# Expert choice in row and column tiles with its expert sums on GpSimd, and a recurrence whose injections cover eight steps and whose waits are gathered

## The chip, the cores and the metric

The program runs on one core of a Trainium2 chip. The metric is the device time of one execution in microseconds. A core has a TensorE (PE in the profile; its weight loads stand apart as PEld), a VectorE (DVE), a ScalarE (ACT), a GpSimd (POOL) and a SyncE (SP), which issues DMAs here. Each engine works through its own list of instructions in order. They meet through semaphores: an instruction, or a register instruction in front of it, waits until a counter has reached a value.

## What is computed

The tensor x (8 batches, 64 channels, 56 x 56 tokens, float32) passes through five stages, all in float32. The change is in the third and the fourth. In the fifth, the loaded rows of the recurrence are only added in another order of columns.

```python
h = tok(x)                                   # window attention
h = h + time_mix(layernorm(h))
h = h + ffn(layernorm(h))                    # expert choice
h = h + rnn(layernorm(h))                    # two-layer recurrence over 3136 tokens
h = h + moe(layernorm(h))                    # expert pairs, top 2 of 8
# ffn, per token:
H = gelu(x @ W1 + b1)                        # 64 -> 256
p = softmax(H @ Wg + bg); e = argmax(p)      # 8 experts
out = p[e] * (H @ Wd[e] + bd[e])             # 256 -> 64
# rnn, per layer and token t (layer 1 reads the states of layer 0):
s[t] = tanh(in[t] @ W_ih.T + b_ih + b_hh + s[t-1] @ W_hh.T)   # 256 wide
out = s_layer1 @ fc_w.T + fc_b
```

## The kernel before, in words

The hidden state stays in SBUF as 28 blocks of 112 tokens by 8 batches of 64 channels. Every engine's list is written by hand. `pipeline(engine, [(lag, stage), ...])` emits the stages of one round in the given order; a stage with lag 2 works on the block that is two behind.

**Expert choice** (`expert_choice`), per block: TensorE turns the normed block (`turn`) and computes the hidden layer (`hid`, L768: every one of four matmuls multiplies 128 rows by a weight whose other half is zero). Then come the gate logits (`gate`, L796, 64 columns of which 56 are zero) and eight expert matmuls of 512 columns (`experts`, L783). VectorE chooses the expert (`choose`, `make_gates`). For each batch it multiplies the expert outputs by the gates (`weigh`, L904) and adds the eight experts with a strided reduction (L897). GpSimd does a part of two layer norms (L139, L170, L174). The block that the recurrence will read is turned in two halves on 64 partitions (`turn_rnn`, L806, `copy_rnn`, L845) and stored to the DRAM tensor `normed_turned`.

**Recurrence** (`recurrence`): 392 rounds of 8 steps. Layer 1 runs 8 steps behind layer 0. The pre-activations of four steps of one layer stand in one PSUM bank (`sums`, two banks per layer, "sides"). In each step TensorE adds the product of the state of layer 0 and its weights (`recur(0, s)`, 16 matmuls of 128 x 32 by 8 columns; the trace shows each float32 matmul as two LDWEIGHTS and MATMUL pairs, so 32 pairs). ScalarE takes the tanh (L1147) into `h[0]`. The same follows for layer 1. Between the steps TensorE injects what does not depend on the last step, for four steps ahead: `inject_x` (w_x times the loaded x, the step with k = 0) and `inject_state` (w_up times `h[0]`, k = 1 and 2); each time 8 matmuls of 32 columns, 16 pairs. VectorE writes the bias into the side of layer 1 beforehand (`set_bias`, L1123), copies `h[1]` to `late` (L1135) and adds the output bias to `p_fc` (`add_bias`, L1118). Step 3 of a round holds `outputs`, the output matmuls of the former round. SyncE loads x for four steps (L980, two halves of a buffer with a semaphore each) and stores `fc` of the round before last (L985):

```python
sp.wait_ge(summed[0], loop * STEP_LOOP + 2)
load(part0, 1)
if former:
    store(loop - 2)
sp.wait_ge(summed[0], loop * STEP_LOOP + (GROUP + 2))
load(part1, 0)
```

The loop's counter stands in a register, so that a wait in a loop needs register instructions ahead of it.

Of the kernel before, what the change touches and what calls it, by code (L numbers as in the profile page):

```python
# [41 lines left out]
GROUP = 4  # L42
# [647 lines left out]
def expert_choice(nc, hidden, ident, bank, d, xt):  # L690
# [5 lines left out]
    with ExitStack() as ctx:  # L696
# [3 lines left out]
        w1 = [sb(f"w1_{which}", [PW, HID]) for which in ("even", "odd")]  # L700
        b1 = sb("b1", [128, KH])
        w_gate = sb("w_gate", [128, KH, B * EXPERTS])
# [10 lines left out]
        weighted = [sb(f"weighted{p}", [TB, EXPERTS, C]) for p in range(2)]  # L713
        chosen = sb("chosen", [TB, BC])
        xT_rnn = [sb(f"xT_rnn{p}", [C, TB, B]) for p in range(2)]
# [3 lines left out]
        rnn_turned, rnn_copied = sem("rnn_turned"), sem("rnn_copied")  # L719
        stored = [sem(f"stored{p}") for p in range(2)]  # L720
        (loaded, zeroed, turned, turned_copied, h_mm, h_ready, gate_mm, chain, shift_done, exp_done, gates_ready,
         gates_turned, gates_copied, expert_mm, weighted_ready, chosen_ready, bias_mm, added) = (sem(n) for n in (
            "loaded", "zeroed", "turned", "turned_copied", "h_mm", "h_ready", "gate_mm", "chain", "shift_done",
            "exp_done", "gates_ready", "gates_turned", "gates_copied", "expert_mm", "weighted_ready",
            "chosen_ready", "bias_mm", "added"))
# [7 lines left out]
        def _(sp):  # L733
            for t, n in ((w1[0], "ffn_w1_even"), (w1[1], "ffn_w1_odd"), (b1, "ffn_b1"), (w_gate, "ffn_w_gate"),
                         (w_down, "ffn_w_down"), (b_down, "ffn_b_down")):
                sp.dma_start(t[:], d[n]).then_inc(loaded, 16)
# [3 lines left out]
            def store(i, par):  # L740
                sp.wait_ge(rnn_copied, i * 2 + 2)
                sp.dma_start(block_cols(xt, i, TB * B), xT_rnn[par][:].rearrange("c t b -> c (t b)"))\
                  .then_inc(stored[par], 16)
# [6 lines left out]
        def _(pe):  # L750
# [10 lines left out]
            def hid(i, par):  # L761
                if is_first(i):
                    pe.wait_ge(loaded, 8 * 16)
                pe.wait_ge(turned_copied, i + 1)
                for n in range(2 * KH):
                    m, side = n // 2, n % 2
                    wait_count(pe, h_ready, i, 2 * KH, n - 1)
                    pe.matmul(p_h[n % 2][:, 0:HALF_TOK], w1[side][:, m * 128:(m + 1) * 128], xT[par][:],  # L768
                              start=True, stop=True).then_inc(h_mm, 1)
# [7 lines left out]
            def experts(i, par):  # L777
                for b in range(B):
                    if b == B // 2:
                        turn_gates(i, par)  # L780
# [4 lines left out]
                    mm.then_inc(expert_mm, 1)  # L785
                pe.wait_ge(gates_copied, i + 1)
# [3 lines left out]
            def gate(i, par):  # L790

                pe.wait_ge(h_ready, i * 2 * KH + 2 * KH)
                wait_former(pe, shift_done, i, ago=1)
                for b in range(B):
                    for m in range(KH):
                        mm = pe.matmul(p_gate[0:TB, b * EXPERTS:(b + B) * EXPERTS], tokens_of(par, m, b),  # L796
                                       w_gate[:, m], start=(m == 0), stop=(m == KH - 1))
                mm.then_inc(gate_mm, 1)

            def turn_rnn(i, par, half):  # L800

                pe.wait_ge(norm_rnn.xn_ready, i + 1)
                wait_count(pe, rnn_copied, i, 2, half)
                for b in range(B // 2):
                    at = (half * B // 2 + b) * C
                    mm = pe.matmul(p_rnn[0:C, b * TB:(b + 1) * TB], norm_rnn.xn[:, par, at:at + C], ident[0:TB, 0:TB],  # L806
                                   start=True, stop=True)
                mm.then_inc(rnn_turned, 1)

            pipeline(pe, [(1, hid), (2, experts), (3, lambda i, par: turn_rnn(i, par, 0)), (1, gate), (0, turn),  # L810
                          (3, lambda i, par: turn_rnn(i, par, 1))], NBLK)

        @block.scalar
        def _(act):
            def copy_turned(i, par):
                act.wait_ge(turned, i + 1)
                wait_former(act, h_mm, i, 2 * KH)
                act.activation(xT[par][:], p_x[:, 0:HALF_TOK], ACT.Copy).then_inc(turned_copied, 1)

            def gelu(i, par):  # L820
                if is_first(i):
                    act.wait_ge(loaded, 8 * 16)
                wait_former(act, expert_mm, i, B)
                for n in range(2 * KH):
# [718 lines left out]
```

## Time and profile before

| | us |
|---|---|
| three runs, median | 4908.9 (4906.9 to 4910.9) |
| profiled execution, its own time | 4902.62 |
| its span, first to last instruction | 4900.8 |
| expert choice, about | 822 to 1597 |
| recurrence, about | 1597 to 4220 |
| expert pairs, about | 4220 to 4900 |
| mean granted TensorE clock | 0.968 of full |

The stage limits are read from the first and last instructions of the stages' tiles. A PE row counts a matmul from its start to its modelled end, so that overlapping matmuls make PE look busy while little is streamed. Register, branch and semaphore instructions are not counted as busy, and idle time is given with the instruction that ended it.

### The profile page before, as it was taken

Reading aid. Unit: us, or ns where it says so; the run is one execution under the profiler, and the core shown is the slowest. Engines: PE = TensorE matmul, PEld = TensorE weight load, DVE = VectorE, ACT = ScalarE, POOL = GpSimd, SP = SyncE. Lnnn points to the kernel's source line nnn. Section 1 sums busy time; section 2 is a strip of 40 time slices with the busy share of each in tenths; the row PEclk is TensorE's granted clock in tenths of the full one; section 3 lists DMA queues with packets and bytes.
Section 4 is the critical chain, followed back from the end, with each engine's and each line's share of the span. In section 5 each row is a group of like instructions: output and inputs, shape, how many; then the busy total and the mean of one; then the engine's idle time right before and its main releaser. Section 6 shows DMA issues by size and latency. Waiting matters only on the chain. (4 is left out here: it accounts for less than half of the span.)

```text
span 4900.8 us, 593477 instructions
## 1 busy us (share of the span) xinstructions
PE 4510.4 (92%) x275028; PEld 3737.5 (76%) x275028; DVE 1901.7 (39%) x4639; ACT 1926.8 (39%) x7566; POOL 798.4 (16%) x624
## 2 busy tenths in 40 slices
PE   7988998999998899999999999999999999788888
PEld 6765665444444899999999999999999999655555
DVE  5755565888887111111111111111111111477776
ACT  3431111223232344444444444444444444455554
POOL 1113443222232000000000000000000000255555
PEclk9989999999999899999999999999999999888888
DMA  1110000000000000000000000000000000000000
GB/s 39 44 28 5 0 0 10 8 8 9 7 9 10 15 5 5 5 5 5 5 5 5 5 5 5 5 5 5 5 5 5 5 5 5 24 19 19 21 20 16
DMA packets 112033, 50.39 MB, mean 10 GB/s; under 512 B 100013, under 2 KB 100846, under 8 KB 111966
## 3 DMA queue, kind: packets, MB, share of 16 engines
q1 hardware_dynamic: 110222, 48.17, 4.4%
q10 hardware_dynamic: 1744, 1.28, 0.1%
q8 instruction: 48, 0.79, 0.1%
q14 instruction: 19, 0.16, 0.0%
HBM read 30.10 MB, written 19.27 MB: 10 GB/s over the span
## 5 line engine op out<-in xcount | busy, mean ns | idle before, releaser
L1022 PE MATMUL bank<-rn_h,rn_w_hh 128*32 128x8 f32 x200960 | 2409.1, 179 | 84.8 <-ACT rn_h L1147 78.0
L1022 PEld LDWEIGHTS bank<-rn_h,rn_w_hh 128*32 128x32 f32 x200960 | 2129.2, 111 | 120.0 <-ACT rn_h L1147 112.8
L1147 ACT ACTIVATE rn_h<-bank 128x16 f32<-128x16 f32 x6280 | 1157.6, 184 | 1464.2 <-PE bank L1022 1226.4
L1022 PE MATMUL bank<-rn_h,rn_w_up 128*32 128x32 f32 x25120 | 598.8, 201 | 0.0
L1135 DVE COPY rn_late<-rn_h 128x64 f32<-128x64 f32 x784 | 146.1, 186 | 1094.4 <-ACT rn_h L1147 1094.4
L1118 DVE TENSOR_TENSOR rn_fc<-bank,rn_fc_bias 64x64 f32<-64x64 f32 x393 | 85.2, 217 | 1205.5 <-PE bank L1050 1205.5
L1022 PEld LDWEIGHTS bank<-rn_h,rn_w_up 128*32 128x32 f32 x25120 | 433.7, 110 | 4.8
L164 POOL MEMSET n_minus_half<- 112x8 f32 x4 | 0.4, 105 | 2674.2 <-POOLq L946 2630.6
L783 PE MATMUL bank<-ec_w_down,ec_hT 128*112 128x512 f32 x896 | 403.4, 598 | 30.1 <-DVE ec_weighted L904 30.1
L783 PEld LDWEIGHTS bank<-ec_w_down,ec_hT 128*112 128x112 f32 x896 | 153.9, 177 | 251.8 <-issue 194.0
L1305 ACT ACTIVATE ep_m_hT<-bank,ep_m_b 128x448 f32<-128x448 f32 x448 | 250.2, 634 | 121.1 <-PE bank L1243 120.8
L1257 PEld LDWEIGHTS bank<-ep_m_w,ep_m_hT 128*48 128x48 f32 (+1 forms) x7168 | 220.9, 130 | 54.8 <-DVE ep_m_weighted L1388 31.3
L1022 PE MATMUL bank<-rn_rnn_x,rn_w_x 128*32 128x32 f32 x12592 | 261.7, 201 | 0.0
L139 POOL TENSOR_TENSOR n_squares<-n_centred 112x512 f32<-112x512 f32 x112 | 116.6, 1041 | 834.9 <-DVE n_centred L132 834.9
L1243 PE MATMUL bank<-ep_xT,ep_m_w 64*128 64x448 f32 x896 | 247.0, 666 | 0.8
L1257 PE MATMUL bank<-ep_m_w,ep_m_hT 128*48 128x64 f32 (+1 forms) x7168 | 236.1, 223 | 0.0
L1419 POOL TENSOR_TENSOR ep_acc<-ep_acc,ep_m_weighted 112x512 f32<-112x512 f32 x168 | 222.0, 1322 | 63.5 <-DVE ep_m_weighted L1388 55.7
L897 DVE TENSOR_REDUCE ec_chosen<-ec_weighted 112x64 f32<-112x512 f32 x224 | 226.8, 1023 | 0.0
L1388 DVE TENSOR_TENSOR ep_m_weighted<-bank,ep_m_gates 112x512 f32<-112x512 f32 x224 | 147.3, 687 | 158.6 <-PE bank L1257 148.2
L170 POOL TENSOR_TENSOR n_rstd<-n_rstd,n_minus_half 112x8 f32<-112x8 f32 x112 | 184.1, 1644 | 14.5 <-DVE n_rstd L148 9.1
L1022 PEld LDWEIGHTS bank<-rn_rnn_x,rn_w_x 128*32 128x32 f32 x12592 | 178.1, 111 | 0.1
L1123 DVE TENSOR_TENSOR bank<-rn_rnn_bias 128x64 f32<-128x64 f32 x786 | 175.1, 223 | 3.4 <-PE bank L1077 3.4
(184 smaller groups left out, 4577.9 us busy)
## 6 DMA issues: line engine op xcount, KB each, us to landing
rn_rnn_x<-normed_turned SPq DMA_DIRECT2D x787, 8.0 KB, 1.9
wa_x<-in_x SPq DMA_DIRECT2D x28, 448.0 KB, 4.5
normed_turned<-ec_xT_rnn SPq DMA_DIRECT2D x28, 224.0 KB, 2.7
rnn_out<-rn_fc SPq DMA_DIRECT2D x392, 16.0 KB
ep_rnn<-rnn_out SPq DMA_DIRECT2D x28, 224.0 KB, 2.7
out<-ep_result SPq DMA_DIRECT2D x28, 224.0 KB, 2.3
ec_w_down<-in_ffn_w_down SPq DMA_DIRECT2D x1, 512.0 KB, 3.8
rn_w_hh<-in_rnn_w_hh SPq DMA_DIRECT2D x2, 256.0 KB, 2.9
```

The lines of the kernel that those rows point to most:

```text
L170: pool.tensor_tensor(self.rstd[:, par], self.rstd[:, par], self.minus_half[:], ALU.pow)\
L783: mm = pe.matmul(p_e[b % 2][0:TB, :], tokens_of(par, m, b), w_down[:, m], start=(m == 0), stop=(m == KH - 1))
L897: dve.tensor_reduce(chosen[:, b * C:(b + 1) * C], weighted[b % 2][:].rearrange("p e c -> p c e"), X, ALU.add).then_inc(chosen_ready, 1)
L1022: return pe.matmul(dst.rearrange("p t b -> p (t b)"), weights, moving, start=start, stop=False, skip_group_check=True, tile_position=(0, Q ...
L1123: dve.tensor_tensor(sums[1][side].rearrange("p j t b -> p j (t b)"), term(0), term(1), ALU.add)\
L1135: dve.tensor_copy(late[:, :, part], h[1][:, :, part]).then_inc(copied, 1)
L1147: act.activation(h[layer][:, :, s % STEP_LOOP], sums[layer][s // GROUP % 2][:, :, s % GROUP], ACT.Tanh)\
L1243: mm = pe.matmul(p_h[e % 2 * 2 + side][:, 0:HALF_TOK], w1[rows, e], xT[par][rows], start=True, stop=True, tile_position=(side * C, 0))
L1257: mm = pe.matmul(p_y[(par + e) % 2][lo:hi, b * C:(b + 1) * C], hT[e % 4][:, b % 2, at + lo:at + hi], w2[:, e * C:(e + 1) * C], start=True, ...
L1305: act.activation(hT[e % 4][:, side], p_h[e % 2 * 2 + side][:, 0:HALF_TOK], ACT.Gelu, bias=b1[:, e:e + 1]).then_inc(h_ready, 1)
L1388: dve.tensor_tensor(by_batch(weighted[e % 4][:]), by_batch(p_y[(par + e) % 2][0:TB, :]), gates[par][:, e::EXPERTS].unsqueeze(2).broadcast_ ...
L1419: pool.tensor_tensor(acc[par][:], acc[par][:] if e > 1 else weighted[0][:], weighted[e % 4][:], ALU.add).then_inc(acc_ready, 1)
```

## The change

In **expert choice** `hid` uses two row tiles (64 rows each, one per half of the pair) instead of zero halves. The gate has 8 columns in two column tiles. VectorE's reduction goes: GpSimd adds the eight experts of two batches in three halvings (`fold`: 8 to 4 to 2 to 1). The turned block for the recurrence stands by pairs of batches on 128 partitions, so that it needs four transposes and one copy. The stages are put in another order on every engine. In the **recurrence** layer 1 runs 16 steps behind. An injection covers eight steps and goes to banks of its own (`terms`), in 2 + 4 portions, one a step, of 4 matmuls with 64 columns. VectorE copies each half from `terms` to `sums` (`open_x`, `open_state`) and copies `h[0]` to `early` (`keep_early`). There is one x buffer for eight steps, loaded by two DMAs. The waits of TensorE are gathered into two waits per round on `opened[1]`.

```diff
-            def turn_over(loop, part0, part1, former):
-
-                sp.wait_ge(summed[0], loop * STEP_LOOP + 2)
-                load(part0, 1)
-                if former:
-                    store(loop - 2)
-                sp.wait_ge(summed[0], loop * STEP_LOOP + (GROUP + 2))
-                load(part1, 0)
...
+            def load(group):
+                for half in range(2):
+                    sp.dma_start(x[0:C, half].rearrange("c t b -> c (t b)"),
+                                 block_cols(xt[half * C:(half + 1) * C], group, STEP_LOOP * PAIRS)).then_inc(x_loaded, 16)
+
+            def store(group):
+
+                sp.wait_ge(fc_free, group + 3)
+                sp.dma_start(rows[bass.ds(group * ROWS, ROWS)], fc[:]).then_inc(stored, 16)
...
+            with sp.Fori(1, LOOPS - 4) as m:
                 loop = sp.snap(m)
+                store(loop - 1)
+                sp.wait_ge(injected[0], loop + 4)
+                load(loop + 4)
...
+                for s in range(STEP_LOOP):
...
+                    pe.wait_ge(h_ready[0], v * STEP_LOOP + (2 * STEP_LOOP + s + 1))
+                    recur(0, s)
+                    if above:
+                        pe.wait_ge(h_ready[1], v * STEP_LOOP + (s + 1))
+                        recur(1, s)
+                    if s == 0 and above:
+                        pe.wait_ge(opened[1], v * 2 + 2)
...
+                    if s < J:
+                        inject_x(s)
...
+                    if J <= s < J + J * J and below:
+                        inject_state(s - J)
+                    if s == J + J * J - 1 and above:
+                        outputs(0)
+                    if s == J + J * J and below:
+                        pe.wait_ge(opened[1], v * 2 + 3)
+                        if above:
+                            outputs(1)
...
+            def steps(v, below, above):
+                dve.wait_ge(h_ready[0], v * STEP_LOOP + (2 * STEP_LOOP + HALF_STEPS + 1))
+                dve.wait_ge(injected[0], v + 4)
+                open_x(0)
+                if below:
+                    dve.wait_ge(injected[1], v + 2)
+                keep_early(0)
...
+                    open_state(0)
+                if above:
+                    dve.wait_ge(fc_mm, v + 1)
+                    keep_late(0)
+                    add_bias(v)
+                dve.wait_ge(h_ready[0], v * STEP_LOOP + (3 * STEP_LOOP + 1))
+                keep_early(1)
+                open_x(1)
+                if above:
+                    dve.wait_ge(h_ready[1], v * STEP_LOOP + (STEP_LOOP + 1))
+                    keep_late(1)
+                if below:
+                    dve.wait_ge(x_loaded, v * 32 + 160)
...
+                    open_state(1)
```

Expert choice, the lists of TensorE, VectorE and GpSimd and the sum of two batches:

```diff
-            pipeline(pe, [(1, hid), (2, experts), (3, lambda i, par: turn_rnn(i, par, 0)), (1, gate), (0, turn),
-                          (3, lambda i, par: turn_rnn(i, par, 1))], NBLK)
+            pipeline(pe, [(1, hid_part(0)), (2, some(0, 2)), (1, hid_part(1)), (2, some(2, 4)), (2, turn_gates),
+                          (1, gate), (2, some(4, 6)), (3, turn_rnn), (2, some(6, B)), (2, bias), (0, turn)], NBLK)
...
-                    dve.tensor_reduce(chosen[:, b * C:(b + 1) * C], weighted[b % 2][:].rearrange("p e c -> p c e"),
-                                      X, ALU.add).then_inc(chosen_ready, 1)
...
+            pipeline(dve, [(3, add_chosen), (3, settle), (3, norm_rnn.bind_centre(dve)), (2, weigh_some(0, 1)),
+                           (0, norm.bind_centre(dve)), (2, weigh_some(1, 2)), (3, norm_rnn.bind_sum(dve)),
+                           (2, weigh_some(2, 3)), (0, norm.bind_sum(dve)), (2, weigh_some(3, 4)), (1, choose),
+                           (2, weigh_some(4, 6)), (1, make_gates), (2, weigh_some(6, B)), (2, add_bias)], NBLK)
...
+                pool.wait_ge(weighted_ready, i * B + (2 * p + 2))
+                w = weighted[p % 2][:]
...
+                pool.tensor_tensor(four[:], w[:, :, 0:4], w[:, :, 4:8], ALU.add).then_inc(folded, 1)
...
+                pool.tensor_tensor(two[:], four[:, :, 0:2], four[:, :, 2:4], ALU.add).then_inc(folded, 1)
...
+            pipeline(pool, [(3, norm_rnn.bind_square(pool)), (0, norm.bind_square(pool)), (2, fold_pair(0)),
+                            (3, norm_rnn.bind_scale(pool, rnn_turned)), (2, fold_pair(1)),
+                            (0, norm.bind_scale(pool, turned)), (2, fold_pair(2)), (2, fold_pair(3))], NBLK)
```

Three places show the order in a round of the recurrence; the names behind "waits" are the semaphores that a row waits for, and `bank` is a PSUM bank. First SyncE before:

```order
L980 ISA [waits rn_summed0]
L980 DMA rn_rnn_x<-normed_turned 64x32
L984 REGISTER_ALU
L985 ISA [waits rn_fc_free]
L985 DMA rnn_out<-rn_fc 64x64
L993 REGISTER_ALU
L980 ISA [waits rn_summed0]
L980 DMA rn_rnn_x<-normed_turned 64x32
```

and SyncE now:

```order
L1009 ISA [waits rn_fc_free]
L1009 DMA rnn_out<-rn_fc 64x64
L1020 REGISTER_ALU
L1003 ISA [waits rn_injected0]
L1003 DMA rn_rnn_x<-normed_turned 64x32
L1003 ISA
L1003 DMA rn_rnn_x<-normed_turned 64x32
```

The store has moved from between the two loads to ahead of both, and its wait on `fc_free` now counts to the value that VectorE's `add_bias` of the same round sets; before it was the value of the round before. Second VectorE, whose round before was

```order
L1117 ISA [waits rn_fc_mm]
L1118 TENSOR_TENSOR rn_fc<-bank,rn_fc_bias 64x64 [waits rn_stored]
L1134 ISA
L1135 COPY rn_late<-rn_h 128x2x32 [waits rn_h_ready1]
L1123 TENSOR_TENSOR bank<-rn_rnn_bias 128x64
L1134 REGISTER_ALU
L1135 COPY rn_late<-rn_h 128x2x32 [waits rn_h_ready1]
L1123 TENSOR_TENSOR bank<-rn_rnn_bias 128x64
```

and whose second half of a round is now

```order
L1143 TENSOR_TENSOR rn_fc<-bank,rn_fc_bias 64x64 [waits rn_stored]
L1177 REGISTER_ALU
L1149 COPY rn_early<-rn_h 128x2x32 [waits rn_h_ready0]
L1152 COPY bank<-bank 128x64
L1181 REGISTER_ALU
L1146 COPY rn_late<-rn_h 128x2x32 [waits rn_h_ready1]
L1184 ISA
L1185 REGISTER_ALU [waits rn_x_loaded]
L1186 REGISTER_ALU [waits rn_opened0]
L1188 REGISTER_ALU [waits rn_staged]
L1156 TENSOR_TENSOR bank<-bank,rn_bias_sum 128x64 [waits rn_fc_free,rn_copied]
```

The wait for the loaded x has moved from TensorE to VectorE, ahead of its last addition (`open_state(1)`), and behind `add_bias` (L1143) in the same round. Third TensorE at step 0 of a round, before:

```order
L1022 MATMUL bank<-rn_h,rn_w_hh 32x8 [waits rn_h_ready1]
L1022 MATMUL bank<-rn_h,rn_w_hh 32x8 x15
L1067 ISA
L1022 MATMUL bank<-rn_rnn_x,rn_w_x 32x32 [waits rn_x_loaded1]
L1022 MATMUL bank<-rn_rnn_x,rn_w_x 32x32 x7
L1059 REGISTER_ALU
L1022 MATMUL bank<-rn_h,rn_w_hh 32x8 [waits rn_h_ready0]
```

and now:

```order
L1041 MATMUL bank<-rn_h,rn_w_hh 32x8 [waits rn_h_ready1]
L1041 MATMUL bank<-rn_h,rn_w_hh 32x8 x15
L1093 ISA
L1049 MATMUL bank<-rn_rnn_x,rn_w_x 32x64 [waits rn_opened1]
L1049 MATMUL bank<-rn_rnn_x,rn_w_x 32x64 x3
L1087 REGISTER_ALU
L1041 MATMUL bank<-rn_h,rn_w_hh 32x8 [waits rn_h_ready0]
```

The injection at step 0 has half as many matmuls and waits for `opened[1]`, that is for `open_state(1)` of the former round; the recurrent matmuls of step 1 stand behind it in TensorE's list.

## Rows read from the trace of the kernel before

**Rows 1.** Busy time of each engine in two stretches; the first line names the columns:

```profile
core 0: us, PE busy (x) PEld busy (x) DVE busy (x) ACT busy (x) POOL busy (x), PEclk, DMA share, GB/s
1080.00:1400.00 320.00, 291.24 (x1146) 148.75 (x1146) 264.80 (x456) 96.24 (x132) 88.82 (x72) 1.00 0.04 9
2000.00:3000.00 1000.00, 970.19 (x93107) 955.19 (x93108) 120.18 (x756) 445.91 (x2419) 0.00 (x0) 1.00 0.03 5
```

**Rows 2.** Output bias of the recurrence: min/median/max ns, first and last start us:

```profile
L1118 DVE TENSOR_TENSOR rn_fc<-bank,rn_fc_bias x393: 216/217/218, 1622.0 to 4217.9; 64x64 f32<-64x64 f32 x197
```

**Rows 3.** Timeline of steps (start us, us, engine, line, operation, idle before):

```profile
2502.75 0.68 PEld L1022 LDWEIGHTS bank<-rn_h,rn_w_hh 128*32 128x32 f32 x64
...
2503.71 0.63 PEld L1022 LDWEIGHTS bank<-rn_h,rn_w_hh 128*32 128x32 f32 x64 [0.28 <-ACT rn_h L1147]
...
2504.46 0.64 PEld L1022 LDWEIGHTS bank<-rn_h,rn_w_hh 128*32 128x32 f32 x64
...
2504.97 0.48 ACT L1147 ACTIVATE rn_h<-bank 128x16 f32<-128x16 f32 x2 [0.28 <-PE bank L1022]
...
2505.21 0.64 PEld L1022 LDWEIGHTS bank<-rn_h,rn_w_hh 128*32 128x32 f32 x64
```

**Rows 4.** Timeline of the same round: VectorE, and SyncE's issues of DMAs:

```profile
2500.59 0.22 DVE L1118 TENSOR_TENSOR rn_fc<-bank,rn_fc_bias 64x64 f32<-64x64 f32 x1 [3.03 <-PE bank L1050]
2500.73 0.18 DVE L1135 COPY rn_late<-rn_h 128x64 f32<-128x64 f32 x1
...
2500.83 0.22 DVE L1123 TENSOR_TENSOR bank<-rn_rnn_bias 128x64 f32<-128x64 f32 x1
...
2500.98 0.52 SPq L985 DMA_DIRECT2D rnn_out<-rn_fc  x1
...
2501.76 3.84 SPq L980 DMA_DIRECT2D rn_rnn_x<-normed_turned  x2
```

**Rows 5.** The x loads: ns of an issue (min/median/max), and us to landing:

```profile
L980 SPq DMA_DIRECT2D rn_rnn_x<-normed_turned x787: 465/473/596, 1601.9 to 4208.5; - x197
...
DMA to landing us min/median/max: 1.8/1.9/2.7
```

**Rows 6.** Timeline of TensorE at the start of the recurrence:

```profile
1606.84 0.61 PE L1022 MATMUL bank<-rn_h,rn_w_hh 128*32 128x8 f32 x32
1607.76 0.62 PE L1022 MATMUL bank<-rn_h,rn_w_hh 128*32 128x8 f32 x32 [0.30 <-ACT rn_h L1147]
...
1630.81 1.03 PE L1022 MATMUL bank<-rn_h,rn_w_hh 128*32 128x8 f32 x64
...
1631.88 0.85 PE L1022 MATMUL bank<-rn_h,rn_w_hh 128*32 128x8 f32 x64
```

**Rows 7.** Stretches as in rows 1: start of the recurrence, then expert pairs:

```profile
1605.60:1632.00 26.40, 18.41 (x1125) 16.88 (x1128) 1.16 (x7) 5.08 (x28) 0.00 (x0) 0.50 0.03 6
4352.40:4355.80 3.40, 1.22 (x5) 0.68 (x6) 2.98 (x10) 0.00 (x0) 3.32 (x4) 1.00 0.00 0
4355.80:4362.60 6.80, 5.08 (x31) 2.36 (x29) 2.74 (x3) 2.65 (x6) 1.93 (x2) 0.50 0.00 0
```

**Rows 8.** Expert choice, 1080 to 1400 us, by form: busy us, mean ns, idle:

```profile
L897 DVE TENSOR_REDUCE ec_chosen<-ec_weighted 112x64 f32<-112x512 f32 x96 | 97.2, 1023 | 0.0
...
L796 PE MATMUL bank<-ec_w_gate,ec_hT 128*112 128x64 f32 x378 | 39.9, 264 | 0.0
...
L768 PE MATMUL bank<-ec_xT,ec_w_even 128*128 128x448 f32 x48 | 24.5, 591 | 15.8 <-ACT ec_hT L826 15.8
...
L806 PE MATMUL bank<-identity,n_xn 112*64 112x112 f32 x192 | 23.5, 265 | 0.0
...
L768 PE MATMUL bank<-ec_xT,ec_w_odd 128*128 128x448 f32 x48 | 22.0, 539 | 0.0
...
L917 DVE TENSOR_TENSOR hidden<-hidden,ec_chosen 112x512 f32 x12 | 8.3, 692 | 0.4
```

**Rows 9.** Expert pairs, 4400 to 4800 us, the same columns:

```profile
L1243 PE MATMUL bank<-ep_xT,ep_m_w 64*128 64x448 f32 x535 | 150.1, 676 | 0.4
...
L1419 POOL TENSOR_TENSOR ep_acc<-ep_acc,ep_m_weighted 112x512 f32<-112x512 f32 x100 | 132.3, 1323 | 36.6 <-DVE ep_m_weighted L1388 32.7
```

More of the change, by code:

```diff
@@ L1056, in step @@
-            def step(ahead, at, s1, x_side, loads, groups):
-                pe.wait_ge(h_ready[0], at + (ahead + 1))
-                recur(0, ahead)
-                if s1 is not None:
-                    pe.wait_ge(h_ready[1], at + (s1 + 1))
-                    recur(1, s1)
-                k = ahead % GROUP
-                behind = ahead - k - GROUP
-                if k == 0:
-                    pe.wait_ge(x_loaded[x_side], loads)
-                    for j in range(J):
-                        inject_x(ahead + GROUP, j)
-                if k in (1, 2) and behind >= 0:
-                    if k == 1:
-                        pe.wait_ge(biased, groups)
-                    for j in range(J):
-                        inject_state(behind, k - 1, j)
@@ new lines, in inject, with inject_x, inject_state, outputs @@
+                return mm
+            def inject_x(j):
+                mm = inject(0, j, w_x[:, j], x[:].rearrange("c n t b -> c t n b"), j == 0)
+                if j == J - 1:
+                    mm.then_inc(injected[0], 1)
+            def inject_state(n):
+                i, j = divmod(n, J)
+                mm = inject(1, j, w_up[:, i, j], early[:, i], n == 0)
+                if n == J * J - 1:
+                    mm.then_inc(injected[1], 1)
+            def outputs(j):
+                for side in range(2):
+                    at = side * HALF_STEPS
+                    mm = pe.matmul(p_fc[at * B:(at + HALF_STEPS) * B, 0:C],
+                                   late[:, j, at:at + HALF_STEPS].rearrange("p t b -> p (t b)"),
+                                   w_fc[:, j], start=(j == 0), stop=(j == J - 1), skip_group_check=True,
+                                   tile_position=(0, at * B))
+                if j == J - 1:
+                    mm.then_inc(fc_mm, 1)
@@ L1084, in _ @@
+            steps(-1, True, False)
             with pe.Fori(0, LOOPS) as m:
[L1085 to L1095 removed]
@@ L1096, in _ @@
-            pe.wait_ge(copied, LOOPS * SIDES + 2)
-            pe.wait_ge(fc_free, LOOPS + 1)
-            outputs()
+                steps(pe.snap(m), True, True)
+            pe.wait_ge(opened[1], LOOPS * 2 + 2)
+            for j in range(J):
+                outputs(j)
         @block.vector
@@ new lines, in keep_early, with open_x, open_state @@
+            def keep_early(side):
+                dve.tensor_copy(early[:, :, halves[side]], h[0][:, :, halves[side]]).then_inc(staged, 1)
+            def open_x(side):
+                dve.tensor_copy(sums[0][side], terms[0][:, :, halves[side]]).then_inc(opened[0], 1)
+            def open_state(side):
+                part = halves[side]
+                dve.tensor_tensor(sums[1][side].rearrange("p j t b -> p j (t b)"),
+                                  terms[1][:, :, part].rearrange("p j t b -> p j (t b)"),
+                                  bias_sum[:].broadcast_to([128, J, HALF_STEPS * B]), ALU.add).then_inc(opened[1], 1)
```

328 lines of the change are left out of this document (160 added, 168 removed).

## The prediction

> **What bounds the kernel now.** I read the busy time of the engines by stretch first, then a timeline of one round of the recurrence, then the groups of the expert choice. The reader is to see in [rows 1] that the recurrence keeps TensorE "busy" for 97% of its time while ScalarE is busy for 45% and VectorE for 12%; and since a matmul's row runs to its modelled end, this does not yet say that TensorE is the bound. The rounds say it: 392 of them lie between the first and the last output bias, (4217.9 - 1622.0) / 392 = 6.62 us each [rows 2], some 2595 us of the 4900.8 us span. Within a round a step starts with the first weight load of the recurrent matmuls. Two steps in a row take 2504.46 - 2503.71 = 0.75 us and 2505.21 - 2504.46 = 0.75 us. In the first, the tanh of layer 0 starts 0.51 us after the step, lasts about 0.2 us, and the next step begins some 0.05 us later [rows 3]. So the step is a loop through TensorE, ScalarE and back: matmuls out, tanh in. The injections lie behind the recurrent matmuls in that time. The step at the round's end (2502.75 to 2503.71) has no injection and is still the longer one, 0.96 us, with 0.28 us of idle time ahead of the next: there the loop branch shows. Eight steps of 0.75 us would be 6.0 us; 0.6 us of a round is branch, outputs and slower steps. In the expert choice a block takes 320 / 12 = 26.7 us, TensorE is busy for 24.3 us of it and VectorE for 22.1 us [rows 1]: both are near the bound.
>
> **The change part by part: the injections.** They go from 48 to 24 matmuls a round (twice as wide). By the above this work is mostly covered by the tanh chain already, so it gives at most what a round has beyond eight steps and the branch, 6.62 - 6.0 - 0.21 = 0.41 us (0.21 is 0.96 - 0.75), 160 us in all, and perhaps nothing. That counts only if nothing new waits.
>
> **The new cycle through the x load.** Something does. I follow one round from the moment R at which TensorE passes the wait for `opened[1]` at step 0. (a) `inject_x(0)`, then the matmuls of step 1: 0.15 us. Steps 1 to 5 are 5 x 0.75 = 3.75 us, so step 6 starts at R + 3.9. (b) The last `inject_state` stands in step 5 (from R + 3.15) behind the 64 recurrent pairs, 0.64 us [rows 3], and takes 0.1 us to issue and 0.2 us to finish; its results are there at about R + 4.05. VectorE then copies to `early` (0.18 us, like the copy to `late`) and does `open_state(0)` (0.22 us, like the bias add, both [rows 4]); with handovers of 0.05 to 0.1 us TensorE gets its second wait at about R + 4.65, and `outputs(1)` is done at R + 4.95. (c) `keep_late(0)` and `add_bias`: 0.18 us apart at most, 0.22 us long, so `fc_free` rises at R + 5.4. (d) Only now may SyncE go on, because its store waits for this very value and both loads stand behind it. Before, the output bias ended at 2500.81, the store was issued at 2500.98 and the following load at 2501.76, 0.95 us after the bias [rows 4]. The second load's issue follows the first by 0.47 us [rows 5] and some 0.2 us of register work, and a load lands 1.9 us after its issue [rows 5]: 0.95 + 0.67 + 1.9 = 3.5 us, so x is there at R + 8.9. (e) VectorE waits for it ahead of `open_state(1)`: about 0.3 us for four waits (bounds 0.1 and 0.5: the trace has no such row; VectorE's starts in [rows 4] are 0.10 to 0.14 us apart), 0.22 us of adding, 0.05 us to TensorE. The next R comes at 9.5 us. It is a closed cycle: inject, five steps, stage, outputs, bias, store, load, open. TensorE has nothing else to do, since the matmuls of step 1 stand behind the wait in its list; steps 6, 7 and 0 end about R + 6.5, and it idles for 3 us. Bounds for the cycle: 9.2 us (landing 1.8, waits 0.1) and 9.9 us (waits 0.5, a slow step or two). Against 6.62 us that is 2.9 us a round, 392 x 2.9 = 1137 us.
>
> **The clock on top.** In the expert pairs the granted clock falls from 1.0 to 0.5, from the 2.4 to the 1.2 GHz level, in a stretch that follows one where TensorE was busy for 1.22 of 3.40 us [rows 7]. In the recurrence it stood at 0.5 while layer 0 ran alone and the first rounds came in slowly [rows 7], and is 1.0 in the dense rounds later [rows 1]. A 3 us wait in each 9.5 us looks like that first case, and I take it that the clock falls in most rounds and comes back within it. At the lower level a step of both layers takes 1631.88 - 1630.81 = 1.07 us [rows 6], 0.32 us more. Between no step and all five of the cycle this costs 0 to 1.6 us a round; I take 2.5 steps, 0.8 us, since the low stretch begins in the idle time and part of it is spent there. A round is then 10.3 us, and the recurrence's part is 392 x (10.3 - 6.62) = 1443 us.
>
> **The longer lead.** Layer 0 alone now runs 16 steps instead of 8. A step alone at the lower clock takes 1607.76 - 1606.84 = 0.92 us [rows 6], 8 x 0.92 = 7.4 us, and the second x load is exposed once: +10 us.
>
> **Expert choice.** TensorE, per block of twelve: hidden layer (24.5 + 22.0) / 12 = 3.9 us [rows 8], with row tiles like the up projection of the expert pairs, 8 x 150.1 / 535 = 2.2 us [rows 9], so -1.7. The gate is 39.9 / 12 = 3.3 us [rows 8] and becomes twice as many, narrower matmuls, between 1.6 and 3.3 us; I take 2.0, so -1.3. The turn for the recurrence, 23.5 / 12 = 2.0 us for 16 instructions [rows 8], becomes 4: -1.4. TensorE comes to 24.3 - 4.4 = 19.9 us, plus a wait for the gates' copy just ahead of the gate, about 0.5 us, plus up to 1.2 us if each of six changes between whole and tiled array costs a matmul's latency of 0.2 us. VectorE loses 97.2 / 12 = 8.1 us [rows 8] and comes to 14 us. GpSimd has 88.8 / 12 = 7.4 us [rows 1] and gains four folds: a two-input add of 512 columns is 1.32 us [rows 9], the halves of it by size 0.7 and 0.4, three handovers 0.3, so 4 x 2.7 = 10.8 us. Its list also starts each round with squares that wait for VectorE's `add_chosen` and two centrings, about 4 us. So GpSimd's own round is 22.2 us, the longest: -4.5 us for 27 blocks, -120. If adds of both engines slow each other, 24.5 us, -60; if only TensorE binds, -150. I take -100.
>
> The same add is 0.69 us on VectorE (8.3 / 12) [rows 8], half of GpSimd's 1.32. The Trainium skill, "GPSIMD Engine Reference", section 4.1 Engine selection, says the same ratio and sends elementwise work on two inputs to VectorE. By that rule the folds would better stand on VectorE, which by these rows would have some 5.4 us more and end at 19.4, with TensorE at 21 the bound, some 30 us less than by my sum. The trace shows GpSimd idle for 72% of this stage, so I do not charge the ratio itself, only GpSimd's own round.
>
> **The sum**, against the profiled execution's own 4902.6 us: 4902.6 + 1443 + 10 - 100 = 6256; the median of the runs lies 6 us above that execution: **6260 us**.
>
> **The rivals.** *The clock holds.* The idle time is in one piece but the dense part is long; in the expert choice TensorE is 91% busy and never loses the clock [rows 1]. Then a round is 9.5 us: 4902.6 + 1137 - 90 + 6 = 5956 us. *The clock stays low through all five steps*: 9.5 + 1.6 = 11.1 us, 4902.6 + 392 x 4.48 - 90 + 6 = 6575 us. *The x load stays hidden, and the round falls to its chain*: this ends on the other side. If x lands before TensorE reaches step 0, at about R + 6.3, nothing waits, and a round is 8 x 0.75 + 0.21 = 6.21 us: 4902.6 - 392 x 0.41 - 90 + 6 = 4658 us. It decides from a load that lands 2.6 us sooner than I find; for it speaks that the loads are short (1.9 us in a round of over 6) and that no row of the round before waits for a DMA [rows 3, 4], against it that the store's wait stands ahead of them in SyncE's list and is for this round's bias.
>
> **How the numbers follow.** Forecast (the clock falls in part of each round, 10.0 to 10.8 us) 0.55; the clock holds 0.28; low throughout 0.07; a stall of less than 2 us that I misjudge 0.05; hidden load 0.05. From 5850 (9.2 us and 150 saved in expert choice) to 6480 (10.8 us, 60 saved) the first two cases are inside, 8 in 10. Faster by over 0.2% (about what a measurement of this kernel tells from no change): 0.05; within it 0.01; slower 0.94.
>
> **What would show it.** Right: idle time of some 3 us ahead of the first `inject_x` weight load of each round, released by VectorE's `open_state`; VectorE idle before that add until an x DMA lands; x loads issued right behind the store; a granted clock of about 0.8 in the recurrence; blocks of 22 us in the expert choice with VectorE no longer near its bound. Wrong: x loads issued early in the round, or rounds under 7 us. If rounds are 9.5 us at full clock, only the clock's term falls.

## The result, and the profile after

| | before | after |
|---|---|---|
| median of the runs, us | 4909.6 (4906.9 to 4910.9) | 6441.7 (6426.5 to 6444.8) |
| ratio, 95% interval | | 1.3115 (1.3093 to 1.3138) |
| profiled execution: own time, span | 4902.6, 4900.8 | 6426.5, 6424.7 |
| expert choice, first to last weighing | 727.2 | 625.0 |
| from there to the first output bias | 43.0 | 57.4 |
| recurrence, first to last output bias | 2595.9 | 4204.3 |
| from there to the end | 682.9 | 685.0 |

The changed kernel is 31% slower. The four pieces differ by -102.2, +14.4, +1608.4 and +2.1 us; with 1.2 us ahead of the first weighing that is the whole difference of the spans, 1523.9 us. The predicted 6260 us lay 3% below the result, which is inside the range (5850 to 6480).

The limits of the pieces come from two rows of the trace of after (min/median/max ns, first and last start):

```profile
L903 DVE TENSOR_TENSOR ec_weighted<-bank,ec_gates x224: 676/691/694, 853.0 to 1478.0; 112x512 f32<-112x512 f32 x112
L1143 DVE TENSOR_TENSOR rn_fc<-bank,rn_fc_bias x393: 212/214/217, 1535.4 to 5739.7; 64x64 f32<-64x64 f32 x197
```

A round is now (5739.7 - 1535.4) / 392 = 10.73 us, where [rows 2] give 6.62. Where it goes stands in the page's groups of after (busy us, mean ns | idle ahead, by releaser):

```profile
L1041 PE MATMUL bank<-rn_h,rn_w_hh 128*32 128x8 f32 x201216 | 2825.0, 190 | 100.0 <-ACT rn_h L1211 82.4
...
L1049 PEld LDWEIGHTS bank<-rn_rnn_x,rn_w_x 128*32 128x32 f32 x6320 | 158.8, 133 | 1209.2 <-DVE bank L1156 1207.3
...
L1156 DVE TENSOR_TENSOR bank<-bank,rn_bias_sum 128x64 f32<-128x64 f32 x786 | 182.9, 233 | 1279.4 <-DMA rn_rnn_x<-normed_turned 1245.1
```

TensorE waits 1207.3 / 392 = 3.08 us a round ahead of `inject_x` for VectorE's `open_state` (L1156), and VectorE waits 3.2 us a round ahead of that for the x load. One round of it, as a timeline of VectorE, SyncE's issues and TensorE's weight loads:

```profile
3004.51 0.22 DVE L1143 TENSOR_TENSOR rn_fc<-bank,rn_fc_bias 64x64 f32<-64x64 f32 x1
...
3004.91 0.51 SPq L1009 DMA_DIRECT2D rnn_out<-rn_fc  x1
...
3005.12 0.63 PEld L1041 LDWEIGHTS bank<-rn_h,rn_w_hh 128*32 128x32 f32 x64 [0.32 <-ACT rn_h L1211]
...
3005.67 1.14 SPq L1003 DMA_DIRECT2D rn_rnn_x<-normed_turned  x2
3008.62 0.23 DVE L1156 TENSOR_TENSOR bank<-bank,rn_bias_sum 128x64 f32<-128x64 f32 x1 [3.23 <-DMA rn_rnn_x<-normed_turned]
3008.91 0.16 PEld L1049 LDWEIGHTS bank<-rn_rnn_x,rn_w_x 128*32 128x32 f32 x8 [3.15 <-DVE bank L1156]
3009.01 0.97 PEld L1041 LDWEIGHTS bank<-rn_h,rn_w_hh 128*32 128x32 f32 x64
```

Output bias, store, both loads, landing, `open_state` and `inject_x` stand each behind the other. The last line is a recurrent step of 0.97 us where the same 64 weight loads took 0.63 us before the wait. The clock tells why, in a table by stretch (columns as in [rows 1]):

```profile
1080.00:1400.00 320.00, 300.05 (x1626) 136.49 (x1628) 229.30 (x421) 96.98 (x140) 239.29 (x253) 0.95 0.03 10
2000.00:3000.00 1000.00, 697.68 (x52885) 673.45 (x52880) 159.07 (x837) 272.88 (x1489) 0.00 (x0) 0.79 0.02 3
...
3005.85:3008.90 3.05, 0.00 (x0) 0.00 (x0) 0.23 (x1) 0.18 (x1) 0.00 (x0) 1.00 0.07 11
3008.90:3012.20 3.30, 3.29 (x224) 3.29 (x228) 0.06 (x1) 0.92 (x5) 0.00 (x0) 0.52 0.00 0
3012.20:3015.60 3.40, 3.21 (x289) 3.01 (x282) 1.10 (x7) 1.57 (x9) 0.00 (x0) 0.96 0.00 0
```

In the recurrence the granted clock is 0.79 (1.00 before). Within the round shown it is still 1.00 while TensorE waits, and falls to 0.5, the 1.2 GHz level, just when the steps go on: 224 rows of matmuls in 3.30 us against 289 in the next 3.40 us. In expert choice, too, it is now 0.95, where [rows 1] have 1.00.

One thing in the section on the change has to be read with care: before, the store waited, by the loops' counters, for the value of the round before. But SyncE's list ran one round ahead of VectorE's, and in time the store was held by the same output bias as now. In [rows 4] it is issued 0.17 us behind that bias, and SyncE's waits between 2000 and 3000 us of before show it in every round (us in total, times, longest):

```profile
SPq L985 <- DVE rn_fc L1118: 262.6, 151, 1.8
```

A load stood behind the store then, too, issued at 2501.76 [rows 4]. It filled the half of the buffer that the injection at 2500.83 had just read, and that half was read again two injections later:

```profile
2500.83 0.23 PEld L1022 LDWEIGHTS bank<-rn_rnn_x,rn_w_x 128*32 128x32 f32 x16
...
2507.46 0.23 PEld L1022 LDWEIGHTS bank<-rn_rnn_x,rn_w_x 128*32 128x32 f32 x16
```

With 1.9 us to land [rows 5] it was there some 3.8 us early. What has changed is thus not the store's wait, but that both loads now stand behind it and that there is one buffer, whose x `open_state` needs in the same round.

### The profile page after: what moved, and what is told of

Same layout as the page of the kernel before. It is cut to its first block and busy times, and to the rows that moved or that the text cites. A ratio compares the mean times of both kernels' runs of the same rounds, so it can differ in the third digit from the quotient of the medians.

```text
span 6424.7 us, 562629 instructions
## 1 busy us (share of the span) xinstructions
PE 4868.9 (76%) x257032; PEld 4032.4 (63%) x257032; DVE 2097.7 (33%) x5996; ACT 1893.3 (29%) x7548; POOL 1068.4 (17%) x960
## 5 line engine op out<-in xcount | busy, mean ns | idle before, releaser
L1041 PE MATMUL bank<-rn_h,rn_w_hh 128*32 128x8 f32 x201216 | 2825.0, 190 | 100.0 <-ACT rn_h L1211 82.4
L1041 PEld LDWEIGHTS bank<-rn_h,rn_w_hh 128*32 128x32 f32 x201216 | 2708.6, 135 | 141.9 <-ACT rn_h L1211 126.8
L1049 PE MATMUL bank<-rn_rnn_x,rn_w_x 128*32 128x64 f32 x6320 | 308.0, 277 | 1173.4 <-DVE bank L1156 1171.7
L1049 PEld LDWEIGHTS bank<-rn_rnn_x,rn_w_x 128*32 128x32 f32 x6320 | 158.8, 133 | 1209.2 <-DVE bank L1156 1207.3
L1049 PE MATMUL bank<-rn_early,rn_w_up 128*32 128x64 f32 x12576 | 618.1, 279 | 0.0
L1156 DVE TENSOR_TENSOR bank<-bank,rn_bias_sum 128x64 f32<-128x64 f32 x786 | 182.9, 233 | 1279.4 <-DMA rn_rnn_x<-normed_turned 1245.1
L1152 DVE COPY bank<-bank 128x64 f32<-128x64 f32 x790 | 180.8, 229 | 1270.4 <-ACT rn_h L1211 1267.5
L784 PE MATMUL bank<-ec_w_down,ec_hT 128*112 128x512 f32 x896 | 437.3, 634 | 3.7 <-DVE ec_weighted L903 3.1
L1149 DVE COPY rn_early<-rn_h 128x64 f32<-128x64 f32 x788 | 153.8, 195 | 839.9 <-PE bank L1049 760.8
L1049 PEld LDWEIGHTS bank<-rn_early,rn_w_up 128*32 128x32 f32 x12576 | 348.4, 144 | 0.0
L784 PEld LDWEIGHTS bank<-ec_w_down,ec_hT 128*112 128x112 f32 x896 | 157.9, 186 | 231.2 <-issue 216.9
L1069 PE MATMUL bank<-rn_w_fc,rn_late 128*32 128x64 f32 x3144 | 241.4, 234 | 3.7 <-DVE bank L1156 3.7
```

What stands on the lines that cost most here:

```text
L784: mm = pe.matmul(p_e[b % 2][0:TB, :], tokens_of(par, m, b), w_down[:, m], start=(m == 0), stop=(m == KH - 1))
L1041: mm = pe.matmul(slot(layer, s)[QUAD * q:QUAD * q + QUAD, j], w_hh[layer][:, i, j, q], former[:, i], start=False, stop=False, skip_group_c ...
L1049: mm = pe.matmul(terms[layer][QUAD * q:QUAD * q + QUAD, j].rearrange("p t b -> p (t b)"), weights[:, q], moving, start=start, stop=False, ...
L1069: mm = pe.matmul(p_fc[at * B:(at + HALF_STEPS) * B, 0:C], late[:, j, at:at + HALF_STEPS].rearrange("p t b -> p (t b)"), w_fc[:, j], start= ...
L1156: dve.tensor_tensor(sums[1][side].rearrange("p j t b -> p j (t b)"), terms[1][:, :, part].rearrange("p j t b -> p j (t b)"), bias_sum[:].b ...
```

## Experiments on the recurrence

The theory is the prediction's: a closed cycle through the x load, and a clock that falls because of the wait in it. The rival is that the gathered waits themselves hold TensorE. Rounds are given, as above, from the first and last output bias of each trace.

**The load ahead of the store.**

```diff
             with sp.Fori(1, LOOPS - 4) as m:
                 loop = sp.snap(m)
-                store(loop - 1)
                 sp.wait_ge(injected[0], loop + 4)
                 load(loop + 4)
+                store(loop - 1)
```

> SyncE issues the x loads ahead of the store in each round; nothing else is changed. Theory (the closed cycle through the x load): the loads now wait only for the injection at step 1, x lands about 4 us into the round, the 3.1 us of idle time ahead of inject_x goes, and with it the fall of the clock. What is left ahead of inject_x is VectorE's tail (keep_late, four waits, open_state(1)) beyond the recurrent matmuls, about 0.35 us. A round is 6.9 us, the granted clock 1.0, the time 6426 - 392 x 3.85 = 4917 us (4850 to 5000). Rival (the gathered waits themselves hold TensorE, load or no load): still over 2 us of idle time ahead of inject_x, rounds of 9 us or more, 5740 us or more.

Measured: 4823.0 us, 0.983 of before (0.981 to 0.985). One issue moved in SyncE's list takes 1619 us off. The output bias of this kernel gives rounds of (4136.3 - 1533.0) / 392 = 6.64 us:

```profile
L1143 DVE TENSOR_TENSOR rn_fc<-bank,rn_fc_bias x393: 212/214/217, 1533.0 to 4136.3; 64x64 f32<-64x64 f32 x197
```

The clock is full in its stretch of the recurrence,

```profile
2000.00:3000.00 1000.00, 954.98 (x85420) 901.18 (x85421) 256.28 (x1354) 443.83 (x2406) 0.00 (x0) 1.00 0.03 5
```

and its page has this group for `inject_x`:

```profile
L1049 PE MATMUL bank<-rn_rnn_x,rn_w_x 128*32 128x64 f32 x6320 | 253.2, 228 | 15.4 <-DMA rn_rnn_x<-normed_turned 1.7
```

The theory holds and the rival falls: all waits are still gathered, and the idle time ahead of `inject_x` is 15.4 us in all, 0.04 us a round. The time is 94 us better than expected and outside the range of 4850 to 5000 us; the 0.35 us for VectorE's tail were wrong, since next to nothing of it is left as idle time ahead of `inject_x`.

**The gathered wait at step 0 taken apart**, alone and with the load first:

```diff
-                    if s == 0 and above:
-                        pe.wait_ge(opened[1], v * 2 + 2)
-                    if s == 0 and not above:
+                    if s == 0:
                         pe.wait_ge(x_loaded, v * 32 + 128)
                         pe.wait_ge(opened[0], v * 2 + 6)
...
+                    if s == J and above:
+                        pe.wait_ge(opened[1], v * 2 + 2)
...
-                    dve.wait_ge(x_loaded, v * 32 + 160)
```

> The store stays ahead of the loads. TensorE at step 0 waits for the loaded x and for open_x(1) of the former round; its wait for opened[1] moves to step 2, and VectorE no longer waits for x. Theory (the closed cycle): x still lands 3.5 us behind the output bias, and the cycle only loses VectorE's waits, open_state(1) and the handover, 0.35 us: rounds of 10.4 us, 6426 - 392 x 0.35 = 6290 us (6200 to 6350). Rival (the gathered wait is the cause): rounds fall below 7 us, about 4900 us.

> Loads ahead of the store, and the gathered wait at step 0 split as in e2_split_wait. Theory: with x there early and VectorE's tail off TensorE's path, a round is its eight steps by the full-clock pitches of the changed kernel's trace (0.77 to 0.85 us, 0.97 with the branch), 6.5 us: 6426 - 392 x 4.24 = 4764 us (4700 to 4850). Rival (the tail of VectorE is covered by the tanh chain): the same as e1_load_first within 20 us.

Measured: 6204.2 us alone (rounds of 10.13 us, 0.60 us less than after; the clock 0.83 over the span), and 4808.5 us together, 0.980 of before (0.978 to 0.982), rounds of 6.60 us. Alone, TensorE now waits for x itself, 245.7 / 99 = 2.48 us a round (waits between 2000 and 3000 us):

```profile
PE bank L1049 <- DMA rn_rnn_x<-normed_turned: 245.7, 99, 2.7
```

Where x is late, a round loses 0.60 us, where 0.35 us was expected. Where x is early, the splitting gives 15 us: there its rival was right, the wait was covered. Behind the store, the gathered wait is thus a small part of the loss.

**The cycle's second load.** Both loads as one DMA, on the changed kernel:

```diff
-                for half in range(2):
-                    sp.dma_start(x[0:C, half].rearrange("c t b -> c (t b)"),
-                                 block_cols(xt[half * C:(half + 1) * C], group, STEP_LOOP * PAIRS)).then_inc(x_loaded, 16)
+                sp.dma_start(x[0:C].rearrange("c n t b -> c n (t b)"),
+                             block_cols(xt, group, STEP_LOOP * PAIRS).rearrange("(n c) f -> c n f", n=2))\
+                  .then_inc(x_loaded, 16)
```

> The changed kernel with its two x loads of a round made into one DMA of the same bytes; order and waits as in the changed kernel. Theory (x's landing is in the closed cycle, and it is the second load's that counts): the issue of the second load, 0.67 us behind the first, leaves the cycle; a round goes from 10.74 to 10.07 us and the time from 6426 to 6426 - 392 x 0.67 = 6165 us (6080 to 6230). Rival (a load of twice the size lands as much later, or the landing isn't what decides): within 40 us of 6426.

Measured: 6223.5 us, rounds of 10.21 us: 0.51 us less, not 0.67. SyncE's issues in this kernel show why:

```profile
3004.90 0.63 SPq L1002 DMA_DIRECT2D rn_rnn_x<-normed_turned  x1
```

One issue takes 0.63 us where the two took 1.14 us, so the cycle loses 0.51 us. What is cut from the loads comes off the round one for one here.

**The clock.** Three matmuls that nobody reads fill the wait:

```diff
                     if s == 0 and above:
+                        for n in range(3):
+                            pe.matmul(bank[7][0:C, :], w_fc[:, 0], fill, start=True, stop=True)
                         pe.wait_ge(opened[1], v * 2 + 2)
```

> Three matmuls of 512 columns, whose result nobody reads, stand on TensorE ahead of the wait for opened[1] in each round: about 2.6 us by the expert matmuls' 0.43 us a row, two rows each, within the 3.1 us of idle time. Theory (the clock falls because of the idle time): the clock stays at 1.0, all steps take 0.77 to 0.85 us, a round is 9.5 us and the time 6426 - 392 x 1.24 = 5940 us (5880 to 6020). Rival (the clock falls with the recurrence's own small matmuls, or the low clock doesn't lengthen the cycle): about 6430 us, clock 0.8.

Measured: 5947.3 us, rounds of 9.50 us. More work makes the kernel 494 us faster than the changed one. The stretch of this kernel in the recurrence,

```profile
2000.00:3000.00 1000.00, 942.59 (x60423) 701.16 (x60412) 179.76 (x951) 308.94 (x1686) 0.00 (x0) 1.00 0.02 3
```

and a round of it as a timeline:

```profile
3003.66 0.32 PE L1049 MATMUL bank<-rn_rnn_x,rn_w_x 128*32 128x64 f32 x8
...
3008.79 0.21 DVE L1147 TENSOR_TENSOR rn_fc<-bank,rn_fc_bias 64x64 f32<-64x64 f32 x1
...
3009.94 1.14 SPq L1003 DMA_DIRECT2D rn_rnn_x<-normed_turned  x2
3012.94 0.23 DVE L1160 TENSOR_TENSOR bank<-bank,rn_bias_sum 128x64 f32<-128x64 f32 x1 [3.27 <-DMA rn_rnn_x<-normed_turned]
...
3013.23 0.32 PE L1049 MATMUL bank<-rn_rnn_x,rn_w_x 128*32 128x64 f32 x8 [0.38 <-DVE bank L1160]
```

The clock stays at 1.00 and the cycle is there undisturbed: VectorE waits 3.27 us for x as before, and from one `inject_x(0)` to the next it is 3013.23 - 3003.66 = 9.57 us. So the wait costs 9.50 - 6.62 = 2.88 us a round, and the clock that falls because of it another 10.73 - 9.50 = 1.23 us.

**What the injections cost.** The kernel before without them:

```diff
-                    for j in range(J):
-                        inject_x(ahead + GROUP, j)
...
-                    for j in range(J):
-                        inject_state(behind, k - 1, j)
```

> The kernel before without the injections of its recurrence (w_x times x and w_up times h[0] are left out; recurrent matmuls, tanh, waits, loads and outputs stay). Theory (the injections lie beside the tanh chain): a round loses at most 0.41 us, 6.62 to 6.2 us or above: 4750 to 4909 us. Rival (they are on TensorE's path): 48 matmuls, 0.02 us of issue for each of 96 weight loads and matmuls, 1.2 us or more a round: below 4450 us.

Measured: 5038 us in the execution with the trace, and 5284 us in the other one. Neither lies in the range of one of the two sides. The stretches of the trace say why for the first:

```profile
2000.00:2600.00 600.00, 593.23 (x39382) 586.56 (x39378) 60.21 (x379) 221.76 (x1211) 0.00 (x0) 0.50 0.03 4
2700.00:4000.00 1300.00, 1239.46 (x104581) 1085.99 (x104569) 159.81 (x1005) 590.00 (x3218) 0.00 (x0) 1.00 0.03 5
```

The clock was at 0.5 from the stage's start until about 2654 us in this execution, with rounds of 7.92 us, and at 1.00 from there on, with rounds of 6.46 us. As a measurement of the injections only the second part counts: 6.62 - 6.46 = 0.16 us a round for all 48 matmuls. They are covered, as the theory says, and a round at full clock can gain no more than that from halving their number.

## Experiments on expert choice

**The new expert choice with the old recurrence** (its loads adapted to the storing by pairs):

```diff
-                sp.dma_start(x[0:C, side * GROUP:(side + 1) * GROUP].rearrange("c t b -> c (t b)"),
-                             block_cols(xt, part, HALF)).then_inc(x_loaded[side], 16)
+                sp.dma_start(x[0:C, side].rearrange("c n t b -> c n (t b)"),
+                             block_cols(xt, part, GROUP * PAIRS).rearrange("(n c) f -> c n f", n=2))\
+                  .then_inc(x_loaded[side], 16)
```

> The new expert choice with the recurrence of before (four-step injections, 8 steps of lead, its waits and its store two rounds late); only its x loads are adapted to the storing by pairs, one DMA each. Theory (all that the change gains is in expert choice, where the changed kernel's stage ended 104 us sooner; the new recurrence without its stall gains nothing): 4909 - 104 = 4805 us (4790 to 4825), the same as e3_both within 20 us, rounds of 6.62 us. Rival (eight-step injections do save 0.2 us a round or more): over 4880 us would be needed for that, that is e3_both lies 80 us or more below this run.

Measured: 4800.3 us, 0.978 of before (0.976 to 0.979), rounds of 6.61 us. That is what the mended new recurrence does as well (4808.5 us, 6.60 us), and the 8 us between them have the sign of the new recurrence's longer lead: from the last weighing to the first output bias 56.8 us with the new one, 39.7 us here. All of the change's gain is in expert choice.

**Two of the four folds moved to VectorE**, on top of the mended recurrence:

```diff
-                           (2, weigh_some(4, 6)), (1, make_gates), (2, weigh_some(6, B)), (2, add_bias)], NBLK)
+                           (2, weigh_some(4, 6)), (1, make_gates), (2, weigh_some(6, B)),
+                           (2, fold_pair(2)), (2, fold_pair(3)), (2, add_bias)], NBLK)
...
-                            (0, norm.bind_scale(pool, turned)), (2, fold_pair(2)), (2, fold_pair(3))], NBLK)
+                            (0, norm.bind_scale(pool, turned))], NBLK)
```

> As e3_both, but of the four folds of a block in expert choice the last two are done by VectorE instead of GpSimd. Theory (GpSimd's own round sets the block's 22.4 us: its folds, then add_chosen and the centring on VectorE, then its squares): GpSimd's list gets 4.9 us shorter, the block falls to TensorE's 21.3 us, 28 x 1.1 = 30 us less than e3_both, 4778 us. Rival (TensorE is the bound already, busy for 94% of the stage): within 10 us of e3_both; if VectorE's two folds (2.6 us) delay the weighing, the block gets longer by up to 2 us, +56 us.

Measured: 4807.6 us, 0.979 of before (0.977 to 0.981), the same as without. GpSimd is busy for 173 of 320 us instead of 239, and nothing comes of it, so its list did not set the block. TensorE's rows of the changed kernel show what did (one block, from one hidden layer to the next turn):

```profile
1098.68 1.02 PE L770 MATMUL bank<-ec_xT,ec_w 64*128 64x448 f32 x4 [0.90 <-ACT ec_xT L825]
1099.63 3.69 PE L784 MATMUL bank<-ec_w_down,ec_hT 128*112 128x512 f32 x8
1103.25 1.02 PE L770 MATMUL bank<-ec_xT,ec_w 64*128 64x448 f32 x4
1104.20 3.69 PE L784 MATMUL bank<-ec_w_down,ec_hT 128*112 128x512 f32 x8
1107.82 0.41 PE L777 MATMUL bank<-identity,ec_gates 112*64 112x112 f32 x2
1108.67 2.00 PE L801 MATMUL bank<-ec_w_gate,ec_hT 128*64 128x8 f32 x64 [0.44 <-ACT ec_gatesT L845]
1110.60 5.38 PE L784 MATMUL bank<-ec_w_down,ec_hT 128*112 128x512 f32 x8
```

TensorE is idle twice, 0.90 and 0.44 us, and otherwise goes from one group to the next. The eight rows of L784 behind the gate take 5.38 us instead of 3.69. The clock is low in this stretch:

```profile
1111.20:1114.70 3.50, 3.50 (x6) 1.33 (x5) 3.15 (x6) 0.26 (x1) 3.34 (x4) 0.51 0.00 0
```

Blocks with such a stretch take 23.3 us each (12 of the 22 in the steady part), blocks without one 22.0 us.

**The two waits covered**, by moving two stages in TensorE's list (on the kernel with the old recurrence), and then the two folds as well:

```diff
-            pipeline(pe, [(1, hid_part(0)), (2, some(0, 2)), (1, hid_part(1)), (2, some(2, 4)), (2, turn_gates),
-                          (1, gate), (2, some(4, 6)), (3, turn_rnn), (2, some(6, B)), (2, bias), (0, turn)], NBLK)
+            pipeline(pe, [(1, hid_part(0)), (2, some(0, 2)), (2, turn_gates), (1, hid_part(1)), (2, some(2, 4)),
+                          (1, gate), (2, some(4, 6)), (3, turn_rnn), (2, some(6, B)), (0, turn), (2, bias)], NBLK)
```

> As e7_old_recurrence, with two stages of expert choice moved in TensorE's list: turn_gates ahead of the second half of the hidden layer, and the turn of the next block ahead of the bias matmul. Theory (TensorE's own list, its two waits included, sets the block: 20.6 us of work, 0.9 us for the copy of the turned block and 0.5 us for the copy of the gates at full clock, and 1.3 us more in a block with a stretch at the low clock): both copies are then covered by other matmuls, a block falls from 22.6 to between 20.6 and 21.2 us, 28 x 1.4 to 28 x 2.0 = 39 to 56 us less than e7_old_recurrence: 4744 to 4761 us. Rival (GpSimd's own round sets the block): within 10 us of e7_old_recurrence, 4790 to 4810 us.

> As e9_reorder, with the last two folds of a block done by VectorE as in e8_folds. Theory (TensorE binds): within 10 us of e9_reorder. Rival (GpSimd's round, 16.7 us of work and 4 us of waiting for VectorE, is the next bound at 21 to 22 us): e9_reorder gains less than 39 us, and this one 15 us or more beyond it.

Measured: 4774.4 us, 0.973 of before (0.971 to 0.975), blocks of 21.8 us; with the folds moved 4749.4 us, 0.968 (0.966 to 0.970), blocks of 20.7 us. The first gave 26 us rather than 39 to 56, the second 25 us more. So both sides were part right: TensorE's list came first, with GpSimd's round right behind it. The stretches, of the first and of the second kernel:

```profile
1080.00:1360.00 280.00, 265.15 (x1502) 116.65 (x1501) 186.79 (x385) 88.22 (x129) 218.97 (x232) 1.00 0.03 11
```

```profile
1080.00:1360.00 280.00, 277.52 (x1594) 122.80 (x1593) 231.36 (x487) 91.24 (x135) 167.25 (x165) 1.00 0.03 11
```

With the two waits covered the clock is 1.00 in both stretches. In the first, TensorE is at 95% and GpSimd at 78%; GpSimd's idle time is the wait for VectorE's centring, and VectorE in turn waits for GpSimd's last fold:

```profile
POOL n_squares L139 <- DVE n_centred L132: 49.9, 26, 2.8
DVE hidden L918 <- POOL ec_chosen L948: 39.4, 13, 3.0
...
PE bank L785 <- DVE ec_weighted L904: 14.3, 26, 0.9
```

(columns: us in total, times, longest). The last line shows that TensorE still waits there, 1.1 us a block, for VectorE's weighing, and keeps the full clock: these rows do not tell which waits cost it. Over some 12.9 blocks GpSimd has 17.0 us of work and 3.9 us of this wait in each, 20.9 us and so near the block's 21.8 us: nearly a closed round. In the second kernel TensorE is busy for 99% of the stretch and is the bound. It is the fastest version here.

## The prediction, point by point

*What bounds the kernel, and the injections.* Right. With all injections gone a round at full clock falls by 0.16 us; with half as many, it is the same (6.60 against 6.61 us). Of "0.41 us, and perhaps nothing" it was the nothing. One row is put to the wrong step: the tanh at 2504.97 belongs to the second of the two steps compared, not to the first; the 0.51 us hold for that one.

*The cycle.* Right, nearly to the hundredth where the clock does not disturb it (e4_filler): `fc_free` predicted at R + 5.4, found 5.34; the loads begin 0.94 us after the bias (0.95); `open_state(1)` starts at R + 9.28 (8.9 plus 0.3); the cycle is 9.57 us in the round shown and 9.50 in the mean (9.5). In this kernel the order of the store and the loads alone decides it (e1_load_first); a second x buffer, the other way to give the loads time, was not built.

*The clock.* It falls, and because of the wait, as said; its size is the term that was too small, 0.8 us a round taken and 1.23 us found. The step that failed is "the low stretch begins in the idle time and part of it is spent there". Of the low time in the recurrence of after only 7% lies in the waits, and the stretch shown above begins with the first steps behind one. The low clock holds for 0.43 of the recurrence, 4.6 us of a round; steps of 1.05 to 1.07 us are 4.3 in that time, not 2.5, each some 0.3 us longer. (1.23 - 0.8) x 392 = 169 us, of the 171 us by which the sum missed the profiled execution. The bound of 1.6 us held. The ends of the range do not follow from the cases named for them: 9.2 us and 150 us saved give 5780 us, 10.8 us and 60 us saved give 6497 us.

*The longer lead.* 10 us taken; from the last weighing to the first output bias it is 14.4 us more than before, and 17.7 us more than with the old recurrence behind the same expert choice (39.7 us, e7_old_recurrence).

*Expert choice.* -100 us taken, -102 found, by a sum that was partly right. The parts of TensorE's work came out: gate 28.2 / 14 blocks = 2.0 us (2.0 taken), hidden layer 2.0 (2.2), and 20.6 us of work in a block without a low stretch, within the 19.9 to 21.1 us that the sum allows. The wait for the gates' copy is 0.44 us (0.5). Left out were the wait for the copy of the turned block, 0.90 us, and the low clock, 0.7 us in the mean. With these TensorE's list takes 22.7 us a block and is the bound, not GpSimd's own round, whose 22.2 us are 21.8 where they show (e9_reorder). Two limits lay 4% apart, and the sum named the wrong one: that -100 came so near is in part luck.

*The rule from the Trainium skill* ("GPSIMD Engine Reference", section 4.1 Engine selection) was weighed at some 30 us for folds on VectorE. The durations agree with its ratio, 1.27 us on GpSimd and 0.68 us on VectorE for the first halving. What it brings depends on the bound: nothing while TensorE's waits set the block (e8_folds), 25 us once they are covered (e10_reorder_folds).

*The rivals.* "The clock holds", 5956 us, was built as e4_filler and gave 5947. "The x load stays hidden", 4658 us, was built as e1_load_first and gave 4823: its round of 6.21 us took every step at 0.75 us, while in the mended kernels steps with injections or outputs take 0.76 to 0.84 us. The halved injections move as many columns in half as many matmuls, and they do not shorten a step.

## What to carry to other kernels

Ahead of every issue in a DMA queue's list, ask what the issues in front of it wait for, and when its data are needed: the load behind the store had 3.8 us to spare with two halves of a buffer, and held up the round when both loads stood there and their x was needed in the same round. Follow the list round once; if the path closes, its length is the round, whatever the engines' busy shares say. And where TensorE gets a wait, cost the wait and then the clock of the work behind it, which here was another 43% on top.

## What was not expected of the hardware

- In the kernel without injections the granted clock stayed at 0.5 for about 1 ms although TensorE's rows leave no gap longer than 0.22 us there: the same loop ran at either level, 7.92 or 6.46 us a round. The kernel before, with the injections, has 1.00 from 2000 to 3000 us [rows 1], where this one has 0.5 until about 2654 us. So work that is "covered" may still be what brings the clock up; that is not shown further, and what ends the low stretch was not tried.
- Small additions on VectorE grew when they met GpSimd's folds. In the changed kernel `ec_shifted` (112 x 64, two inputs in SBUF) takes 1256 ns in the mean, and 226 ns where the order of e9_reorder keeps it away from a fold. In this timeline of the changed kernel it ends as GpSimd's addition ends:

```profile
1111.12 1.26 POOL L941 TENSOR_TENSOR ec_four<-ec_weighted 112x512 f32<-112x512 f32 x1
1111.24 1.22 DVE L883 TENSOR_TENSOR ec_shifted<-ec_logits,ec_top 112x64 f32<-112x64 f32 x1
1112.46 0.73 POOL L943 TENSOR_TENSOR ec_two<-ec_four 112x256 f32<-112x256 f32 x1
...
1112.49 0.77 DVE L684 SCALAR_TENSOR_TENSOR ec_key<-ec_shifted,ec_order 112x64 f32<-112x64 f32 x1
```

  The Trainium skill, "Advanced Engine Details and Errata", section GPSIMD Details, says that GpSimd shares a read and a write interface with VectorE and conflicts with VectorE's operations on two SBUF inputs. The trace agrees for the folds: reductions with one input beside them stay at 220 ns. It does not for every operation of GpSimd: beside `n_rstd` (112 x 8, two inputs), which runs during it in e9_reorder, `ec_shifted` keeps its 226 ns.
